# Head loop of a fused attention and expert kernel: the values of a quad's second half multiplied one step sooner

**Trace summary.** How to read it: one execution, slowest core, us unless ns; L and a number is a source line. 1 busy time by engine, 2 the same in 40 slices (tenths; PEclk the granted TensorE clock), 3 DMA queues, 4 the chain that set the end, 5 groups by cost and what they waited for, 6 DMA issues and landing times.

```text
span 103.9 us, 1831 instructions; the slowest of 8 cores (103.5 to 103.9 us)
## 1 busy us (share of the span) xinstructions
PE 98.2 (95%) x556; PEld 75.3 (73%) x556; DVE 84.3 (81%) x220; ACT 73.2 (70%) x147; POOL 46.8 (45%) x59
## 2 busy tenths in 40 slices
PE   6989999999989999999999999979999999999990
PEld 2346665665848878678788889837888878897990
DVE  6558989777984689999499998857779999995951
ACT  5568597979851499988597973974199999655410
POOL 7732889999319203984040406004000999700000
PEclk9999999999999999999999999999999999999999
DMA  1989998999999998139999999999992000000001
GB/s 35 173 189 303 301 320 243 301 334 249 251 292 300 323 364 326 55 82 235 334 249 356 287 298 311 315 325 297 331 341 84 0 6 0 0 0 3 0 0 50
DMA packets 6779, 21.47 MB, mean 207 GB/s; under 512 B 881, under 2 KB 1778, under 8 KB 6770
## 3 DMA queue, kind: packets, MB, share of 16 engines
q1 hardware_dynamic: 6626, 21.23, 66.7%
q10 hardware_dynamic: 144, 0.13, 0.4%
HBM read 21.23 MB, written 0.13 MB: 206 GB/s over the span
## 4 chain that ended last, share of the span: by engine, by line
PE 87%; DVE 4%; DMA 3%; ACT 1%; issue 1%; SPq 0%; DVEq 0%; ACTq 0%
PE ps L1039 35%; PE ps L1062 12%; PE ps L1079 8%; PE ps L1051 5%; PE ps L898 5%; PE ps L930 4%; PE ps L885 4%; DMA mem<-in_mem 3%; PE ps L949 1%; PE ps L942 1%; PE ps L912 1%; PE ps L1104 1%; DVE k_bd L672 1%; PE ps L866 1%; PE ps L843 1%
## 5 line engine op out<-in xcount | busy, mean ns | idle before, releaser
L349 POOL TENSOR_TENSOR w_lo<-raw,w_hi 128x512 fp32r<-128x512 f32 x19 | 33.4, 1782 | 37.7 <-ACT w_hi L445 37.7
L445 ACT ACTIVATE w_hi<-raw 128x512 fp32r<-128x512 f32 x48 | 27.6, 627 | 0.0
L349 DVE TENSOR_TENSOR w_lo<-raw,w_hi 128x512 fp32r<-128x512 f32 x33 | 24.9, 795 | 0.1
L1039 PE MATMUL ps<-w_hi,hT_hi 128*128 128x512 f32 (+2 forms) x52 | 22.2, 426 | 0.0
L1039 PE MATMUL ps<-w_lo,hT_hi 128*128 128x512 f32 (+2 forms) x52 | 20.4, 393 | 0.0
L748 DVE SCALAR_TENSOR_TENSOR arena<-arena,rout,ps 128x96 f32<-128x96 f32 (+10 forms) x59 | 15.2, 324 | 2.9 <-ACT arena L542 2.7
L1039 PE MATMUL ps<-w_hi,hT_lo 128*128 128x512 f32 (+2 forms) x52 | 16.2, 393 | 0.0
L1062 PE MATMUL ps<-w_down,unitT 128*128 128x256 f32 (+1 forms) x56 | 13.4, 381 | 0.0
L542 ACT ACTIVATE arena<-ps,rstd 128x512 f32<-128x512 f32 (+1 forms) x13 | 8.7, 684 | 6.3 <-PE ps L1039 6.3
L626 DVE TENSOR_REDUCE neg_max<-ps 128x2 fp32r<-128x512 f32 x16 | 10.6, 689 | 2.2 <-PE ps L885 2.2
L1039 PEld LDWEIGHTS ps<-w_hi,hT_hi 128*128 128x128 f32 x52 | 9.8, 188 | 2.8 <-issue 0.6
(11 more groups left out here) (166 smaller groups left out, 149.6 us busy)
## 6 DMA issues: line engine op xcount, KB each, us to landing
raw<-in_weights SPq DMA_DIRECT2D x26, 512.0 KB, 9.1
w_down<-in_weights SPq DMA_DIRECT2D x13, 512.0 KB, 9.7
late<-in_late SPq DMA_DIRECT2D x1, 224.0 KB, 5.9
proj<-in_proj ACTq DMA_DIRECT2D x1, 131.0 KB, 3.3
x<-in_x SPq DMA_DIRECT2D x1, 128.0 KB, 3.0
mem<-in_mem SPq DMA_DIRECT2D x1, 128.0 KB, 3.3
out_x<-x SPq DMA_DIRECT2D x1, 128.0 KB, 1.7
gather<-in_gather SPq DMA_DIRECT2D x1, 72.0 KB, 11.2
```

The source lines that it names most:

```text
L349: eng.tensor_tensor(piece("lo", j, p), piece("raw", j, p), piece("hi", j, p).bitcast(F32), ALU.subtract).then_inc(lo_done[who], 1)
L445: high = Splitter(act, "A", lambda o, i: act.activation(o, i, ACT.Copy))
L1039: m = pe.matmul(o, rows_part[:, k, :], weights_part[:, slot, b, k * UNITS:k * UNITS + n], start=(i == 0), stop=(i == len(steps) - 1))
```

**Starting point.**

| what | us |
|---|---|
| median of 2 runs | 105.69 (105.52 to 105.86) |
| profiled execution, its own time | 105.91 |
| its span on the slowest core (of 103.5 to 103.9) | 103.9 |
| TensorE matmul busy | 98.2 (95%) |
| VectorE busy | 84.3 (81%) |
| ScalarE busy | 73.2 (70%) |
| GpSimd busy | 46.8 (45%) |

**Task.**

```python
def _L0_xattn_ref(target, source, target_mask, source_mask, Wq, bq, Wk, bk, Wv, bv):
    # SIZE 128, HEADS 16, HEAD_DIM 8, t = s = 256
    q = jnp.einsum('oc,bct->bot', Wq, target) + bq[None, :, None]
    k = jnp.einsum('oc,bcs->bos', Wk, source) + bk[None, :, None]
    v = jnp.einsum('oc,bcs->bos', Wv, source) + bv[None, :, None]
    # reshaped to (b, HEADS, HEAD_DIM, .)
    dot = jnp.einsum('bhdt,bhds->bhts', q, k) / math.sqrt(HEAD_DIM)
    mask = target_mask[:, :, :, None] * source_mask[:, :, None, :]
    dot = mask * dot - (1.0 - mask) * NEG
    amap = jax.nn.softmax(dot, axis=-1) * mask
    out = jnp.einsum('bhts,bhds->bhdt', amap, v)
    return out.reshape(b, HEADS * HEAD_DIM, t)

x = x + _L0_xattn_ref(_layernorm(x), ctx_2048, ...)
x = x + _L0_ffn_ref(_layernorm(x), ...)      # 16 experts, top 4, and a shared one
x = x + _L1_xattn_ref(_layernorm(x), ctx_2048, mask_BxS2_bk0)
x = x + _L1_ffn_ref(_layernorm(x), ...)      # 32 experts, top 8
```

**Modification.** With `VALUES_LAG` = 2 the loop multiplied values at m = 3, 5, 7 and 9: at each odd m those of the two units that end at m - 2. Now the values of a quad's first half stay at m = 3 and 7. Those of its second half come at m = 4 and 8 rather than at m = 5 and 9: behind the new quad's `with_maxima`, the `scores_for_max` of that step and its fill or transposes, and ahead of the new quad's first `scores_for_exp`. What is multiplied is the same.

```diff
@@ -52,7 +52,6 @@
 WARM_NORM, WARM_COPY, WARM_EXP = (2, 1), 1, 2
-VALUES_LAG = 2
 GATHERED = HEADS // 2 + P // 2
@@ -978,9 +977,10 @@
                         t = pe.transpose(ps[0][:, k * P:(k + 1) * P], mem_c[:, k * P:(k + 1) * P], ident)
                     t.then_inc(B["mem_turned"], 1)
-                v = m - VALUES_LAG
-                if v > 0 and v % PAIR:
-                    values(*unit_of(v)[:2])
+                if m > 0 and m % PER == 0:
+                    values(m // PER - 1, 1)
+                elif m > 0 and m % PER == PER - 1:
+                    values(m // PER, 0)
                 stay_warm(WARM_EARLY.get(i, 0), 3)
                 if m >= 0 and m % PER == 0:
                     scores_for_exp(m)
```

**After the run.** Run time went up by 0.96%.

The changed kernel took 107.36 us (median of 24 runs, 106.79 to 108.27), the kernel before 106.65 us beside it (23 runs, 105.52 to 107.59). The ratio is 1.0096, with a 95% interval from 1.0067 to 1.0125: about 1.0 us slower, well within 2%. Ratios and mean spans are of fast runs alone, so four of the 23 (107.12 us and more, over 1.5% above the fastest) are not in the ratio, and it is somewhat larger than that of the medians.

The account below looks back on a forecast made before the run. TensorE and ScalarE, both nearly gapless in the head loop, were taken as the bound. About 0.55 us at exponential 4 plus 0.15 to 0.2 us at quad 2 made about +0.7 us: 106.3 us, range 105.4 to 106.8 us.

Parts of the forecast that it names:

- the path: Head loop, first place: values delay exponential 4 about 0.55 us; back-to-back ScalarE passes this on to the query copy at 21.89.
- the price at the second quad: Before exponential 8: values take 0.57 us against the query copy's 0.38, so ScalarE's 0.59 us wait grows 0.15 to 0.2 us.
- the gain from the filled gap: Scores waiting for ScalarE's query copy, both places: values fill the gap, giving TensorE at most 0.25 us twice, 0.5 in all.
- the level of the time: Whole kernel: the forecast of 106.3 us adds about 0.7 us to the kernel before, taken at 105.69 us from two runs.

**Why the prediction was wrong in size and right in direction.**

**The cause.** The changed kernel was 0.96% slower (interval 0.67 to 1.25%), about 1.0 us. The change moved two groups of value matmuls from a place where they were free to one where they hold up ScalarE's next exponential. The measure is the stretch from ScalarE's second query copy to the first matmul of the readout behind the head loop, as the median of the cores. With the two groups left out altogether, it stayed at 13.60 us, as in the kernel before (13.61 us). With them moved ahead of the new quad's first exponential scores it was 14.56 us. Moving the first quad's group alone gave 14.09 us, the second's alone 14.07 us. On the cores of the changed kernel it was 14.55 to 14.58 us, on those of the kernel before 13.58 to 13.72 us, and from the readout to the end both took 72.6 to 72.8 us.

**Right in the main: the path.** It was forecast that exponential 4, the first of the second quad, would start about 0.55 us late and that ScalarE, which works back to back, would hand the delay on to the third query copy. It started 0.49 us late, and the interval from it to the third query copy was 3.32 us in both kernels. With one weight split taken out of ScalarE's queue at that point, this interval fell to 2.93 us in the changed kernel; in the kernel before the same edit left it at 3.30 us. So it is the split in ScalarE's queue that carries 0.39 of the 0.49 us on. Not as forecast, ScalarE does not work back to back as far as the copy: the chain of waits leaves it after exponential 5 (21.62 us) and goes over TensorE, and ScalarE waits 0.22 us before the copy.

**Wrong: the price at the second quad.** This is the step that failed, the term of the sum that was mis-sized: 0.15 to 0.2 us were forecast, on the ground that the values run beside ScalarE's 0.38 us query copy, and 0.47 us were measured. The copy was not free to hide anything. TensorE covered it with one scores matmul (0.23 us, line 884) and two transposes (0.22 us, line 978). The values (line 929) began only where the transposes ended, and the exponential's scores (line 897) behind them:

```profile
23.29 0.23 PE ps L884
23.52 0.22 PE ps L978 x2
23.74 0.57 PE ps L929 x8
24.31 0.45 PE ps L897 x2
```

ScalarE's copy ran from 23.33 to 23.71 beside the first two steps. The sum with the right terms is 0.49 + 0.47 = 0.96 us, where about 0.7 us was forecast; 0.96% of 105.69 us is 1.0 us.

**Wrong: the gain from the filled gap.** The scores behind ScalarE's copy took 0.50 us with the weight load exposed, and the values were to fill that gap, 0.25 us at each quad. Behind the values the scores took 0.45 us, so 0.05 us was gained at that step: their weight load begins only at 24.24, after 0.41 us in which TensorE loaded no weights. The Trainium skill (TensorEngine Tiling (Array Packing), Key Properties) says that a change of the tiling mode drains TensorE; the trace agrees, with 0.43 to 0.45 us for the step behind the values against 0.23 us for the same kinds of steps elsewhere. In the kernel before, the step behind the values was the scores for a maximum (line 885 there); the third line is the next such step, without values ahead of it:

```profile
19.58 0.43 PE ps L885
20.01 0.24 PE ps L898 x2
20.25 0.23 PE ps L885
```

What TensorE did save was that this price no longer fell on the step at the old place. It went into waits: 0.62 us idle in 8.93 us, against 0.04 in 7.97.

**Wrong: the level of the time.** 106.3 us with a range up to 106.8 was forecast on two runs of the kernel before, 105.69 us; beside the changed kernel it ran at 106.65 us (median), 0.96 us higher. The time of 107.36 us lies above the range for that reason: with the two terms right but the level as it was, the forecast would have been 106.7 us, inside the range; with the level right but the terms as they were, about 107.3 us, outside it. The level came from two runs and is no step of the argument; the price of the second quad is one.

**What the chain of waits did not say.** In the kernel before, it ran over TensorE alone through this stretch, and TensorE was idle for 0.04 us of 7.97. Yet taking 1.14 us of its steps out of the chain there gained nothing: with them gone, the chain ran over ScalarE's exponential, the split and the next exponential at both places, and these ended when TensorE's steps had ended. When the values were put in the same sooner step but behind the scores, exponentials 4 and 8 were on time and it still cost 0.60 us, through a wait for VectorE's maximum in the first quad and one for an exponential in the second. Neither wait is in the chain of the kernel before.

**What stays open.** The times do not follow the spans everywhere. With the split moved in the changed kernel, its time was 0.92% over the kernel before (0.6 to 1.23%), although the mean span was only 0.69 us longer and the stretch 0.57 us; the slowest core's span was 0.91 us longer. With the values left out, the time was 0.46% lower (0.15 to 0.76%), although stretch and mean span were those of the kernel before. And the mean span of the changed kernel was 104.5 us where the kernel before showed 103.4 us in the later comparisons; of these 1.1 us the stretch holds 0.95.

**What to carry to other kernels.**

Where two engines hand work to and fro without gaps, the chain that ended last names only one of them. Before moving work to fill a wait, see what fills its old place: here the matmuls stood in time in which TensorE would have waited for ScalarE anyway, and were free. In this kernel independent work was free only behind the instruction that starts the other full engine, and late enough not to hold up the next such instruction. Moved ahead of it, 0.57 us of work cost 0.49 and 0.47 us; moved only behind it, but too soon, both groups together still cost 0.60 us.

**What the runs showed of the hardware.**

Two small matmuls of one head (128x32 weights, 256 columns) took 0.55 us of the chain, and the eight of four heads 0.57 us, so six of the eight were nearly free. The Trainium skill (TensorEngine Tiling (Array Packing), Key Properties) says that different tiles of the array can load and multiply in parallel; the 0.55 and 0.57 us agree with it. Leaving out three of the four heads therefore took almost no time off TensorE.

The time of an execution is not only its spans: the changed kernel's times lay 2.4 us above its slowest core's span on average, those of the kernel with only the first quad moved 2.0 us. Differences of half a microsecond were plain in the mean span (103.89 against 103.40 us with one quad's group moved) and hardly seen in the time (ratios of 1.002 and 1.0038).
